# A mixture-of-experts routing done block by block, with fixed room under each expert, at the end of a fused two-layer model

**Profiler page.** The page is one execution under the profiler, slowest core; times in us unless marked ns, Lnnn a source line. Parts: engine busy times, 40 slices in busy tenths (PEclk is TensorE's granted clock), DMA queues, the critical chain, the costliest instruction groups (busy, mean ns, idle before and its releaser), DMA issues.

```text
span 1061.1 us, 44652 instructions
## 1 busy us (share of the span) xinstructions
PE 866.9 (82%) x17239; PEld 686.3 (65%) x17239; DVE 753.4 (71%) x3032; ACT 519.2 (49%) x1605; POOL 359.2 (34%) x565
## 2 busy tenths in 40 slices
PE   3667768438788788775799999999999999999486
PEld 1345544325455555554489999999999999976253
DVE  4448895796655556556788888888888888876043
ACT  0446767305544445444445555555555555545082
POOL 0316664575566565553011111111111111100553
PEclk9668998559999999998699999999999999997785
DMA  8700006111122222222500000000000000002223
GB/s 243 279 9 2 0 1 213 40 38 38 38 66 66 65 68 64 65 41 79 185 4 2 0 0 0 0 0 0 0 0 0 0 0 0 0 2 61 66 70 104
DMA packets 30137, 50.64 MB, mean 48 GB/s; under 512 B 7969, under 2 KB 19161, under 8 KB 30074
## 3 DMA queue, kind: packets, MB, share of 16 engines
q1 hardware_dynamic: 23578, 36.95, 10.8%
q0 software_dynamic: 6496, 12.84, 4.6%
HBM read 38.40 MB, written 11.38 MB: 47 GB/s over the span
## 4 chain that ended last, share of the span: by engine, by line
PE 41%; issue 4%; DVE 3%; ACT 1%; DMA 1%; SPq 0%; POOL 0%; DVEq 0%; POOLq 0%; ACTq 0%
PE quad L1456 19%; PE bank L1456 16%; PE quad L1471 1%; PE bank L1471 1%; PE quad L1845 1%; PE quad L1848 1%; DVE post L1616 0%; DMA post<-y_scratch 0%; PE bank L1815 0%; ACT post L1567 0%; PE bank L1833 0%; DVE post L1655 0%; PE bank L1444 0%; DVE post L1630 0%; SPq L1723 0%
## 5 line engine op out<-in xcount | busy, mean ns | idle before, releaser
L1456 PE MATMUL quad<-post,area 128*128 128x32 f16 (+1 forms) x7520 | 236.7, 182 | 3.1 <-DVE post L1661 2.1
L1456 PEld LDWEIGHTS quad<-post,area 128*128 128x128 f16 x7520 | 216.7, 96 | 17.1 <-DVE post L1661 6.2
L1456 PE MATMUL bank<-post,area 128*128 128x32 f16 (+1 forms) x6260 | 193.2, 180 | 4.9 <-DVE post L1661 3.3
L1456 PEld LDWEIGHTS bank<-post,area 128*128 128x128 f16 x6260 | 176.0, 96 | 17.6 <-DVE post L1661 3.8
L1409 POOL COPY post<-post 128x32 f32 (+1 forms) x126 | 28.5, 226 | 340.7 <-DVE post L1661 340.7
L1553 ACT ACTIVATE post<-post 128x96 f32<-128x96 f32 x252 | 71.3, 283 | 131.3 <-DVE post L1616 131.3
L885 POOL DMA_INDIRECT y_scratch<-area x78 | 76.8, 985 | 88.8 <-DVE area L1272 78.7
L974 PE MATMUL quad<-w0s,area 128*128 x312 | 60.9, 275 | 50.2 <-DVE area L1272 50.2
L1616 DVE TENSOR_REDUCE post<-quad 128x96 f32<-128x192 f32 x378 | 99.4, 263 | 2.9 <-PE quad L1456 2.6
L1616 DVE TENSOR_REDUCE post<-bank 128x96 f32<-128x192 f32 x378 | 98.9, 262 | 3.5 <-PE bank L1456 2.1
L1567 ACT ACTIVATE post<-post 128x32 f32<-128x32 f32 x252 | 57.8, 229 | 64.8 <-DVE post L1630 64.8
(11 more groups left out here) (328 smaller groups left out, 1793.9 us busy)
## 6 DMA issues: line engine op xcount, KB each, us to landing
w0s<-in_w SPq DMA_DIRECT2D x12, 768.0 KB
area<-in_rec SPq DMA_DIRECT2D x7, 640.0 KB
post<-y_scratch SPq DMA_DIRECT2D x8, 504.0 KB
area<-in_w SPq DMA_DIRECT2D x4, 768.0 KB
area<-in_f SPq DMA_DIRECT2D x2, 1024.0 KB, 7.4
area<-in_patches SPq DMA_DIRECT2D x1, 1488.4 KB
x_scratch<-post SPq DMA_DIRECT2D x1, 1472.0 KB, 7.3
area<-in_taps SPq DMA_DIRECT2D x1, 1350.0 KB
```

Source lines behind the costliest of these rows:

```text
L1456: mm = pe.matmul(at[0][:, at[1] + out.start:at[1] + out.stop], rec_w[:, w, s, m * P:(m + 1) * P], operand, start=False, stop=False, skip_g ...
```

**Starting point.**

| item | value |
|---|---|
| time, median of three runs | 1062.26 us |
| the profiled execution: its own time, and its span | 1062.9 us, 1061.1 us |
| PE busy (matmuls), share of the span | 866.9 us, 82% |
| VectorE (DVE) busy | 753.4 us, 71% |
| ScalarE (ACT) busy | 519.2 us, 49% |
| GpSimd (POOL) busy | 359.2 us, 34% |
| DMA, mean rate over the span | 48 GB/s |

**Reference program.**

```python
def _L1_ffn_ref(x, W1, b1, W2, b2, Wg, bg):      # W1 (8,128,256), W2 (8,256,128)
    xf = x.reshape(Bs * Ns, Ds)
    logits = xf @ Wg + bg
    idx = jnp.argmax(logits, axis=-1)
    out = jnp.zeros_like(xf)
    for e in range(8):
        h = jax.nn.relu(xf @ W1[e] + b1[e])
        y = h @ W2[e] + b2[e]
        out = jnp.where((idx == e)[:, None], y, out)
    return out
...
h = h + _L1_attn_ref(_layernorm(h), ...)         # the recurrence
h = h + _L1_ffn_ref(_layernorm(h), ...)
```

**Patch.** Each expert gets room for all 2016 tokens (`CAP` = 2048 rows) in the sorted array, at a fixed place, so a token's row no longer depends on how many tokens the other experts got. Logits, choice, counting and rows are done for each of the four blocks in turn, and the scatters of a block wait for that block's rows alone. The array grows to 19,328 rows; it is cleared from the start of the recurrence, in whole rows with the row numbers written over two words of each. The 23 tiles of tokens are now found by a table of row starts (a third row of `expert1_at`), read into registers by SyncE, with one load of 128 rows for each tile and six loads under way at most. `expert_f`'s arithmetic grows by four small operations. Part of the splitting of the expert weights (`f_high`, `f_low`) moves to the last steps of the recurrence, and the rest to between the blocks. Eight identity products in the fourth norm and seven between the logits are left out; the 44 remain, without a change of what they wait for.

```diff
@@ -76,7 +76,8 @@
 F_ROW = 2 * F0
-X1_LOADS = (0, 1, 3, 7, 12, 17, NT1)
+CAP = (TOKENS + P - 1) // P * P
+XS_ROWS = E1 * CAP + NT1 * P
@@ -96,8 +97,8 @@
     y_dram = nc.dram_tensor("y_scratch", (PAIRS + NT * P, D), F32, kind="Internal").ap()
-    xs_dram = nc.dram_tensor("x1_scratch", (NT1 * P, XR), F32, kind="Internal").ap()
-    y1_dram = nc.dram_tensor("y1_scratch", (TOKENS + NT1 * P, D), F32, kind="Internal").ap()
+    xs_dram = nc.dram_tensor("x1_scratch", (XS_ROWS, XR), F32, kind="Internal").ap()
+    y1_dram = nc.dram_tensor("y1_scratch", (TOKENS + XS_ROWS, D), F32, kind="Internal").ap()
@@ -291,10 +292,10 @@
         ID = D
-        PADS = NT1
+        PADS = XS_ROWS // P
         xs_words = xs.rearrange("p t n -> p (t n)")
-        blank = xs_words[:, 0:ID]
-        pad_ids = xs_words[:, ID:ID + PADS * (XR - ID)].bitcast(I32).rearrange("p (u n) -> p u n", u=PADS)
+        blank = xs_words[:, 0:XR]
+        pad_ids = xs_words[:, XR:XR + 2 * PADS].bitcast(I32).rearrange("p (u n) -> p u n", u=PADS)
@@ -306,8 +307,9 @@
         slot = view(TILES, SEQ).bitcast(I32)
-        expert1_f = view(3, SEQ)
-        expert1_at = view(2 * NT1, 1).bitcast(I32).rearrange("p (a i) -> p a i", a=2)
+        expert1_f = view(5, SEQ)
+        expert1_at = view(3 * NT1, 1).bitcast(I32).rearrange("p (a i) -> p a i", a=3)
+        row_base = view(E1, SEQ)
         x1T = view(4 * XW2 // 2).bitcast(F16).rearrange("p (u n) -> p u n", u=4)
...
@@ -1379,8 +1381,17 @@
                 sp.dma_start(f_raw[:, half, :], f_in[half].rearrange("e p n -> p e n")).then_inc(sg("f_in"), 16)
+            sp.wait_ge(sg("numbers"), NUMBERS + 2)
+            rows = xs_dram.rearrange("(u p) n -> p u n", p=P)
+            sp.dma_start(rows, blank.rearrange("p (u n) -> p u n", u=1).broadcast_to([P, PADS, XR])
+                         ).then_inc(sg("xs_clear"), 16)
+            sp.wait_ge(sg("xs_clear"), 16)
+            sp.dma_start(rows[:, :, ID:ID + 2].bitcast(I32), pad_ids).then_inc(sg("xs_clear"), 16)
         def rec_pool(pool):
+            pool.wait_ge(sg("routed"), NBLK + 1)
+            pool.memset(blank, 0.0).then_inc(sg("numbers"), 1)
+            pool.iota(pad_ids, [[P, PADS], [0, 2]], base=TOKENS, channel_multiplier=1).then_inc(sg("numbers"), 1)
             normed(pool, "ln3", 1)
@@ -1418,7 +1429,8 @@
-        LOW_FIRST, LOW_AHEAD = 1, 7
+        LOW_FIRST = 3
+        LOW_BEHIND = {0: (3,), 1: (4, 5), 2: (6, 7), 3: ()}
@@ -1578,9 +1590,11 @@
                                    ).then_inc(sg("f_high"), 1)
-                if isinstance(t, int) and t == SEQ + 1:
                     act.wait_ge(sg("f_in"), 32)
                     f_high(act, 0)
+                if isinstance(t, int) and t == SEQ + 1:
+                    f_high(act, 1)
+                    f_high(act, 2)
                 if isinstance(t, int) and t in (SEQ + 2, SEQ + 3):
@@ -1677,8 +1691,10 @@
                     store_low(1, n1 - 1, v)
-                if isinstance(t, int) and t == SEQ + 2:
+                if isinstance(t, int) and t == SEQ:
                     dve.tensor_tensor(centre1, ident, mean_mat[:, :], ALU.subtract).then_inc(sg("centre1"), 1)
+                if isinstance(t, int) and t in (SEQ + 1, SEQ + 2):
+                    f_low(dve, t - SEQ - 1)
                 if isinstance(t, int) and t in (SEQ + 3, SEQ + 4):
@@ -1705,27 +1721,32 @@
-        ROWS1_BANK = (5, 6, 2, 3)
-        PREFIX1, EXPERT1 = bank[4], bank[0]
+        ROWS1_BANK = FC_BANK
+        COUNT_BANK = (7, 4, 5, 6)
+        LOGITS1 = [bank[b][0:SEQ, 0:QUARTER * E1] for b in COUNT_BANK]
+        PREFIX1 = [bank[b][0:SEQ, 2 * QUARTER * E1:(3 * QUARTER + (b == COUNT_BANK[-1])) * E1] for b in COUNT_BANK]
+        EXPERT1 = bank[7]
         EW1 = TILES * E1
...
         TURN_AHEAD1, DOWN_LAG1 = 2, 2
-        x1_load = [next(g for g in range(len(X1_LOADS) - 1) if i < X1_LOADS[g + 1]) for i in range(NT1)]
+
+        def fetched1(i):
+            return 16 * (W_FETCHES[i % EARLY] + 2 + i // EARLY)
         def last_sp(sp):
-            sp.wait_ge(sg("numbers"), NUMBERS + 2)
-            rows = xs_dram.rearrange("(u p) n -> p u n", p=P)
-            sp.dma_start(rows[:, :, 0:ID], blank.rearrange("p (u n) -> p u n", u=1).broadcast_to([P, PADS, ID])
-                         ).then_inc(sg("xs_clear"), 16)
-            sp.dma_start(rows[:, :, ID:XR].bitcast(I32), pad_ids).then_inc(sg("xs_clear"), 16)
+            sp.wait_ge(sg("route_dve"), AFTER["expert1"])
+            row_of = [nc.values_load(expert1_at[0:1, 2, i:i + 1], engines=(mybir.EngineType.SP,), min_val=0,
+                                     max_val=XS_ROWS - P,
+                                     skip_runtime_bounds_check_because="rows of an expert's tiles, or of the rest's")
+                      for i in range(NT1)]
             sp.wait_ge(sg("x1_out"), 16 * TILES)
-            for g in range(len(X1_LOADS) - 1):
-                i, n = X1_LOADS[g], X1_LOADS[g + 1] - X1_LOADS[g]
-                sp.dma_start(xs[:, i:i + n, :], xs_dram[i * P:(i + n) * P, :].rearrange("(u p) n -> p u n", p=P)
-                             ).then_inc(sg(f"fetched{g}"), 16)
+            for i in range(NT1):
+                if i >= EARLY:
+                    sp.wait_ge(sg(f"fetched{i % EARLY}"), fetched1(i - EARLY))
+                sp.dma_start(xs[:, i, :], xs_dram[bass.ds(row_of[i], P), :]).then_inc(sg(f"fetched{i % EARLY}"), 16)
             sp.wait_ge(sg("y1_out"), 16 * NT1)
@@ -1738,17 +1759,14 @@
             pool.wait_ge(sg("centred"), NORM["ln4"] + NBLK)
-            pool.memset(blank, 0.0).then_inc(sg("numbers"), 1)
-            pool.iota(pad_ids, [[P, PADS], [0, XR - ID]], base=TOKENS, channel_multiplier=1
-                      ).then_inc(sg("numbers"), 1)
             pool.iota(xrow[:, :, ID:XR].bitcast(I32), [[SEQ, TILES], [0, XR - ID]], base=0, channel_multiplier=1
...
             pool.wait_ge(sg("numbers"), NUMBERS + 4)
-            pool.wait_ge(sg("route_dve"), AFTER["slot"])
             for t in range(TILES):
                 if t % QUARTER == 0:
+                    pool.wait_ge(sg("route_dve"), AFTER["slot"] + 2 * (t // QUARTER))
                     pool.wait_ge(sg("x16_low"), NBLK + t // QUARTER + 1)
@@ -1771,44 +1789,50 @@
                 variance_of(pe, "ln4", j, HALF_BLK, LN4_BANKS[NBLK])
-            keep_clock(pe, bank[6], 8)
             pe.wait_ge(sg("inverted"), STAGES["ln4"] + AGAIN["ln4"])
...
             pe.wait_ge(sg("fg_in"), 48)
-            for t in range(TILES):
-                normed(pe, "ln4", t * NBLK // TILES + 1)
-                mm = pe.matmul(bank[7][0:SEQ, t * E1:(t + 1) * E1], xn[:, t * SEQ:(t + 1) * SEQ], fg_w,
-                               start=True, stop=True)
-                if t % 2 == 1 and t < TILES - 2:
-                    keep_clock(pe, bank[6], 1)
-            mm.then_inc(sg("f_logits"), 1)
+            def logits_of(j):
+                normed(pe, "ln4", j + 1)
+                for u in range(QUARTER):
+                    t = j * QUARTER + u
+                    mm = pe.matmul(LOGITS1[j][:, u * E1:(u + 1) * E1], xn[:, t * SEQ:(t + 1) * SEQ], fg_w,
+                                   start=True, stop=True, skip_group_check=True)
+                mm.then_inc(sg("f_logits"), 1)
+
             def rows_of(j):
...
-            rows_of(0)
-            rows_of(1)
-            pe.wait_ge(sg("route_dve"), AFTER["taken1"])
-            pe.matmul(PREFIX1[0:SEQ, 0:EW1 + E1], const16[0:SEQ, K_BEFORE:K_BEFORE + SEQ], taken1, start=True, stop=False,
-                      skip_group_check=True)
-            for t in range(TILES):
-                mm = pe.matmul(PREFIX1[0:SEQ, (t + 1) * E1:EW1 + E1], const16[0:SEQ, K_ALL:K_ALL + SEQ],
-                               taken1[:, t * E1:(t + 1) * E1].rearrange("p (z e) -> p z e", z=1).broadcast_to(
-                                   [SEQ, TILES - t, E1]), start=False, stop=t == TILES - 1, skip_group_check=True)
-            mm.then_inc(sg("route_pe"), 1)
-            rows_of(2)
-            rows_of(3)
+            def prefix_of(j):
+                pe.wait_ge(sg("route_dve"), AFTER["taken1"] + 2 * j)
+                tiles = QUARTER + (j == NBLK - 1)
+                first, out = j * QUARTER, PREFIX1[j]
+                pe.matmul(out, const16[0:SEQ, K_BEFORE:K_BEFORE + SEQ], taken1[:, first * E1:(first + tiles) * E1],
+                          start=True, stop=False, skip_group_check=True)
+                for t in range(first + tiles - 1):
+                    to = max(t + 1 - first, 0)
+                    mm = pe.matmul(out[:, to * E1:tiles * E1], const16[0:SEQ, K_ALL:K_ALL + SEQ],
+                                   taken1[:, t * E1:(t + 1) * E1].rearrange("p (z e) -> p z e", z=1).broadcast_to(
+                                       [SEQ, tiles - to, E1]), start=False, stop=t == first + tiles - 2,
+                                   skip_group_check=True)
+                mm.then_inc(sg("route_pe"), 1)
+
+            for j in range(NBLK):
```

(86 more changed lines are left out.)

**Estimate beforehand.** Behind the recurrence, GpSimd's chain (all rows known, then 16 scatters, then the first large load) was taken to bound the kernel before. 1062.3 - 3 (earlier tiles) + 0.5 (weight splitting) gave about 1059.8; predicted 1059.5 us, 1053 to 1066.

**After the run.** The edit cost 2.7% of the run time.

The changed kernel takes 1095.08 us (median of 10 runs, 1092.51 to 1095.77) against 1065.81 us for the kernel before, run beside it (10 runs, 1061.07 to 1071.77): the ratio is 1.027, 95% interval 1.0246 to 1.0293. It is 29 us slower.

What follows compares the result with a forecast made beforehand.

Steps and rivals of the forecast that it cites:

- The clearing of the larger array lies beside the recurrence and should cost nothing: Beside the recurrence: clearing the larger array was to add no time.
- The first scatter about 9 us earlier: Behind the recurrence: first scatter near 973.5 us instead of 982.5, last ending near 994 instead of 1002.8.
- So the wait moves from the loads to TensorE, and the expert tiles start about 3 us earlier: Ahead of the expert tiles: identity products run from about 994 to 1005 us, so tiles start about 3 us earlier.
- the sum: Whole kernel: 1062.3 us, less 3 for earlier expert tiles, plus 0.5 for splitting weights, about 1059.8 us.
- Splitting weights in the last steps, 0.5 us: Last steps of the recurrence: splitting expert weights there may cost 0.5 us.
- The clock decides the rest: Expert tiles: a tile of 13 instructions costs about 1.5 us at clock 1.00 or 2.0 us at 0.50.
- slow part shorter by ten tiles: Expert tiles: ten fewer tiles at the low clock would gain 5 us more.
- low clock over all tiles: Expert tiles: fewer identity products leave the clock low over all 23 tiles, costing some 6 us.
- The rival on the slow side: Behind the recurrence: low clock costs 6 us, register loads 4 more, 1068 us; slower by over 0.5% had chance 0.14.

**Why the prediction was wrong.**

The forecast was 1059.5 us, with 1053 to 1066 as its range; the changed kernel took 1095.1 us, 29 us more than the kernel before beside it.

- **"The clearing of the larger array lies beside the recurrence and should cost nothing": this step failed, and it is the main cause.** With the early clear alone put into the kernel before, it took 1088.1 us against 1068.0, 20 us of the 29; in the changed kernel's own trace the recurrence takes 444.3 us instead of 426.2. DMA queues that stood nearly idle were taken for free room. There are two costs. Clearing the rows (10.5 MB) costs 11 to 12 us at the start of the recurrence and nothing 95 us later, at the same 281 GB/s: moved there, TensorE did 511 matmuls in 15 us beside it and 510 without. At the start the engines still fetch their instructions by DMA (in the kernel before up to 568 us, then not until 926), and TensorE stood still about 2 us a piece, with nothing in the profile to release it. That the fetches come late in full DMA engines fits the transfers recorded and the effect of the place, but it is argued and not shown: no single fetch was followed. The Trainium skill's page "Runtime: NRT & Kernel Launch", section "Instruction fetch mechanics", says that an engine's instructions come in blocks of 16 KiB over DMA, mostly hidden. The trace agrees with the size (40 packets, 0.66 MB, so 16.5 KB each), and the idle pieces would be a fetch that is not hidden beside a full clear. The second cost is the row numbers: 19,328 writes of 8 bytes, 0.15 MB in 25 to 28 us, slow the recurrence in both places, by 6.1 us in the changed kernel, where the granted clock stayed at 1.00, and by 10.5 us in the run with the late clear, where TensorE did 280 matmuls in 15 us instead of 510 and its granted clock fell to 0.67. Hand-overs between engines then took up to 2.1 us. The Trainium skill's page "DMA: Bandwidth & Descriptors", section "Specifications", says that below 512 bytes the DMA engines read, modify and write; the rate of 5 GB/s agrees with slow pieces, but what they share with the engines stays open. It isn't the reading of SBUF: with both transfers from DRAM the loss was the same.
- **The first scatter about 9 us earlier: right.** Forecast near 973.5 us, 7.0 us behind the norm's first block; measured 6.8 us behind it, against 16.1 in the kernel before. The last ends 30.1 us behind it, 2.6 later than forecast (27.5), since GpSimd waited 2.9 us for the fourth block.
- **"So the wait moves from the loads to TensorE, and the expert tiles start about 3 us earlier": the mechanism was right, two terms were mis-sized.** Forecast was a start of the 44 identity products 27.5 us behind the norm's first block; it was 37.3, and the first tile followed right on them. The 23 register loads took 8.6 us, 0.37 each, where the sum had 6.5 us for them, some 14 small operations and three transposes together; the kernel before hid them behind its wait for half of the scatters. With the loads moved between the tiles the products started 0.3 us after the table. And VectorE paused for 4.5 us at the fourth block, which the sum did not have; with the scatters held back until all rows were known the pause was gone, and the table of experts came 5.6 us earlier. So the tiles start 8.9 us later than before, not 3 earlier, and the part behind the recurrence takes 116.3 us instead of 107.6 (104.0 to 108.1 in the three runs that only add the clear to the kernel before). With the loads moved between the tiles it took 108.2, with the scatters held back 111.9.
- **Splitting weights in the last steps, 0.5 us: right.** Two of the last steps take 6.8 us together instead of 6.3.
- **"The clock decides the rest": this step failed too, without cost to the total.** A slow part shorter by ten tiles was to give 5 us, a low clock over all tiles to cost 6. The granted clock over the tiles was 0.89 instead of 0.73, though fifteen identity products were left out, and TensorE was busy for 32.6 us instead of 36.5; yet the tiles took 42.7 us instead of 42.6. GpSimd's scatters of the results came in rounds of three every 5.0 to 5.1 us in both kernels. What sets that pace was not tried; it was not the clock.
- **The rival on the slow side** had the register loads delay the products by 4 us more, which came out, and a low clock over the tiles, which did not; it ended at 1068 us (its terms on top of the sum of 1059.8 give 1069.8). It had no loss in the recurrence, where most of the time went.

What stays open: why the 8-byte writes and the scatters hold up the hand-overs between other engines. Beyond the two losses (18.2 to 20.0 us and 8.7 us) the medians leave 0.6 to 2.4 us of the 29.3, less than the spread of the kernel before.

**What to carry to other kernels.**

Idle DMA queues do not make a transfer free for the stage beside it. Here the clearing of whole rows cost nothing once the engines repeated a loop and the profile showed no more transfers of instructions, and 11 to 12 us ahead of that; so look for these transfers and start a large one behind them. Pieces of 8 bytes cost 6 to 12 us in every run that wrote 19,328 of them, so they are worth avoiding; a version with the row numbers inside the whole rows was not run. Room for the worst case is paid for in clearing: a quarter of the room under each expert gave back 9.7 us. Work made ready sooner gains nothing when the chain behind it, here table, register loads and identity products, is the longer one: count what a wait used to hide before taking the wait away. And before a gain is booked for a higher clock, look whether the stage runs at TensorE's pace at all.

**What the runs showed of the hardware.**

- A transfer at 281 GB/s beside a repeating loop cost TensorE nothing (511 matmuls in 15 us against 510), and beside writes of 8 bytes at 5 GB/s it did 280, at a granted clock of 0.67; where the clock stayed at 1.00, such writes still cost 6.1 us in 25.
- A load of one word from SBUF into a register of TensorE took 0.37 us, 23 in a row 8.6 us.
- GpSimd's indirect DMAs in flight beside small dependent steps of VectorE and TensorE went with a pause of 4.5 us between two of them, in the same place in three kernels (4.4 to 5.8 us), and without the overlap it was gone (1.34 us, released by TensorE's counts).
- With a granted clock of 0.89 instead of 0.73 the 23 expert tiles took the same time, 42.7 us against 42.6.
